# One transfer for all parameters, and q's second half projected ahead of a layer's first scores

## The diff under test

The four parameter tensors (group norm weight and shift, q/k/v biases, output biases) are laid side by side on the host in one array of 128 rows of 40 floats. One transfer on SyncE's queue, behind the eight of x and ahead of the first weights, brings it in; the four transfers that ScalarE issued are gone. The tiles of before are views of the one that it fills. And the projection of q's second half for the first pair of heads, `("q", 0, 1)`, moves from behind the first scores of a layer to in front of them, on TensorE and on ScalarE, in both layers.

```diff
-FIRST_K, FIRST_Q, SECOND_K = ("k", 0, 0), ("q", 0, 0), ("k", 0, 1)
-
-BETWEEN = [("q", 0, 1), ("v", 0, 0)]
+FIRST_K, FIRST_Q, SECOND_K, SECOND_Q = ("k", 0, 0), ("q", 0, 0), ("k", 0, 1), ("q", 0, 1)
+
+BETWEEN = [("v", 0, 0)]
...
-        bias = sb("bias", [P, LAYERS * PAIRS, 3])
-        gnw = sb("gnw", [P, KC])
-        gnb = sb("gnb", [P, KC])
+        per_partition = sb("per_partition", [P, LAYERS * PAIRS * 3 + (2 + LAYERS) * KC])
+        ends = [0, LAYERS * PAIRS * 3]
+        for count in (KC, KC, LAYERS * KC):
+            ends.append(ends[-1] + count)
+        bias = per_partition[:, ends[0]:ends[1]].rearrange("p (t j) -> p t j", j=3)
+        gnw = per_partition[:, ends[1]:ends[2]]
+        gnb = per_partition[:, ends[2]:ends[3]]
+        obias = per_partition[:, ends[3]:ends[4]].rearrange("p (l c) -> p l c", l=LAYERS)
...
@@ sync
             for c in range(KC):
                 for half in range(2):
                     sp.dma_start(acc[:, c, halves[half]], x[c * P:(c + 1) * P, halves[half]]).then_inc(acc_ready[c], 16)
+            sp.dma_start(per_partition[:], pm[:, :]).then_inc(params, 16)
             for n, (kind, pair) in enumerate(FIRST_W):
...
@@ tensor
-            for key in (FIRST_K, FIRST_Q, SECOND_K):
+            for key in (FIRST_K, FIRST_Q, SECOND_K, SECOND_Q):
                 run(0, key)
             for layer in range(LAYERS):
                 scores(layer, 0)
...
                 if layer + 1 < LAYERS:
-                    for key in (FIRST_K, FIRST_Q, SECOND_K):
+                    for key in (FIRST_K, FIRST_Q, SECOND_K, SECOND_Q):
                         run(layer + 1, key)
...
@@ scalar
-            act.wait_ge(acc_ready[0], 32)
-            act.dma_start(gnw[:], gn[0]).then_inc(params, 16)
-            act.dma_start(gnb[:], gn[1]).then_inc(params, 16)
-            act.dma_start(bias[:], b.rearrange("t p j -> p t j")).then_inc(params, 16)
-            act.dma_start(obias[:], pb.rearrange("l p c -> p l c")).then_inc(params, 16)
...
-            for key in (FIRST_K, FIRST_Q, SECOND_K):
+            for key in (FIRST_K, FIRST_Q, SECOND_K, SECOND_Q):
                 take(0, key)
...
@@ vector
-            dve.wait_ge(params, 64)
+            dve.wait_ge(params, 16)
             coefficients()
```

More of the change, by code:

```diff
@@ L73, in group_banks @@
 def group_banks():
-    order = [(0, ("norm", "mean")), (0, ("norm", "var")), (0, FIRST_K), (0, FIRST_Q), (0, SECOND_K)]
+    order = [(0, ("norm", "mean")), (0, ("norm", "var")), (0, FIRST_K), (0, FIRST_Q), (0, SECOND_K), (0, SECOND_Q)]
     for layer in range(LAYERS):
@@ L80, in group_banks, with build @@
         if layer + 1 < LAYERS:
-            order += [(layer + 1, FIRST_K), (layer + 1, FIRST_Q), (layer + 1, SECOND_K)]
+            order += [(layer + 1, FIRST_K), (layer + 1, FIRST_Q), (layer + 1, SECOND_K), (layer + 1, SECOND_Q)]
     return {key: n % 2 for n, key in enumerate(found for found in order if found[1][0] != "turn")}
-def build(nc, x, w, b, gn, pb, y):
+def build(nc, x, w, pm, y):
     C, T = x.shape
@@ L118, in build @@
         averager = sb("averager", [P, P])
-        bias = sb("bias", [P, LAYERS * PAIRS, 3])
-        gnw = sb("gnw", [P, KC])
-        gnb = sb("gnb", [P, KC])
+        per_partition = sb("per_partition", [P, LAYERS * PAIRS * 3 + (2 + LAYERS) * KC])
[6 more added lines that the diff above has]
+        obias = per_partition[:, ends[3]:ends[4]].rearrange("p (l c) -> p l c", l=LAYERS)
         oscale = sb("oscale", [P, LAYERS])
-        obias = sb("obias", [P, LAYERS, KC])
         stats = sb("stats", [P, KC, 2, 6])
@@ L665, in coefficients @@
                 dve.wait_ge(rstd_ready, 1)
-                nc.vector.tensor_tensor(coef_a[:], rstd[:], gnw[:], ALU.mult).then_inc(dve_own, 1)
+                nc.vector.tensor_tensor(coef_a[:], rstd[:], gnw, ALU.mult).then_inc(dve_own, 1)
                 last_step()
@@ L669, in coefficients @@
                 last_step()
-                own(nc.vector.tensor_tensor(coef_b[:], gnb[:], coef_b[:], ALU.subtract))
+                own(nc.vector.tensor_tensor(coef_b[:], gnb, coef_b[:], ALU.subtract))
                 dve.sem_inc(coef_ready, 1)
@@ L854, in lay_channels @@
         return np.asarray(v).reshape(C // P, P).T
+    biases = np.concatenate([lay_bias(L0_conv_qkv_b), lay_bias(L1_conv_b_qkv)])
     arrays = {
         "w": np.concatenate([lay_in(np.asarray(L0_conv_qkv_w).T, np.asarray(L0_conv_proj_w).T), lay_in(L1_conv_w_qkv, L1_conv_w_proj)]),
-        "b": np.concatenate([lay_bias(L0_conv_qkv_b), lay_bias(L1_conv_b_qkv)]),
-        "gn": np.stack([lay_channels(L0_conv_gn_w), lay_channels(L0_conv_gn_b)]),
-        "pb": np.stack([lay_channels(L0_conv_proj_b), lay_channels(L1_conv_b_proj)]),
+        "pm": np.concatenate([biases.transpose(1, 0, 2).reshape(P, -1), lay_channels(L0_conv_gn_w), lay_channels(L0_conv_gn_b),
+                              lay_channels(L0_conv_proj_b), lay_channels(L1_conv_b_proj)], 1),
     }
```

## The program it belongs to

```python
# layer 0, x2 is (512, 1024) per image, 8 heads of 64 channels
xn  = group_norm(x2, 32 groups, eps=1e-6) * gn_w + gn_b
qkv = qkv_w @ xn + qkv_b
w   = softmax((q * s).T @ (k * s))          # s = 64 ** -0.25, 1024 x 1024 per head
h   = proj_w @ (w @ v) + proj_b
x   = (x2 + h) / sqrt(2)
# layer 1, no norm
qkv = x.T @ w_qkv + b_qkv
x   = x + (softmax(q @ k.T / 8) @ v) @ w_proj + b_proj
```

## The kernel as it stood

| | before |
|---|---|
| time, median of 3 | 487.72 us |
| time of the profiled execution | 487.11 us |
| its span, slowest core (core 3) | 485.4 us |
| spans of the 8 cores | 481.9 to 485.4 us |
| granted TensorE clock of the cores | 0.990 to 0.996 |
| PE busy | 447.1 us (92%) |
| DVE busy | 368.1 us (76%) |
| ACT busy | 252.6 us (52%) |
| POOL busy | 214.2 us (44%) |
| DMA queue q1 (issued by SyncE) | 26784 packets, 68.71 MB |
| DMA queue q10 (issued by ScalarE) | 5344 packets, 6.84 MB |

### Profiler output for the unedited kernel

The page is one execution under the profiler, slowest core; times in us unless marked ns, Lnnn a source line. Parts: engine busy times, 40 slices in busy tenths (PEclk is TensorE's granted clock), DMA queues, the critical chain, the costliest instruction groups (busy, mean ns, idle before and its releaser), DMA issues. The chain is left out here.

```text
span 485.4 us, 8499 instructions; the slowest of 8 cores (481.9 to 485.4 us)
## 1 busy us (share of the span) xinstructions
PE 447.1 (92%) x2756; PEld 293.7 (61%) x2756; DVE 368.1 (76%) x502; ACT 252.6 (52%) x437; POOL 214.2 (44%) x205
## 2 busy tenths in 40 slices
PE   0389999999999999988999999999999999988995
PEld 0267767665666656544876776765566665644584
DVE  3555776888888868888765577688888886889842
ACT  1536565555646545554543556555564654555554
POOL 1033455545544644654332345554553453346511
PEclk9999999999999999988999999999999999999999
DMA  7400576997878888878700057789788775777863
GB/s 196 108 1 1 145 184 171 207 207 171 204 182 185 177 190 191 203 184 195 163 2 2 18 143 193 176 189 212 185 200 185 174 194 129 168 182 182 190 161 123
DMA packets 32171, 76.08 MB, mean 157 GB/s; under 512 B 10112, under 2 KB 11136, under 8 KB 32128
## 3 DMA queue, kind: packets, MB, share of 16 engines
q1 hardware_dynamic: 26784, 68.71, 59.5%
q10 hardware_dynamic: 5344, 6.84, 6.7%
HBM read 10.51 MB, written 2.10 MB: 26 GB/s over the span
## 5 line engine op out<-in xcount | busy, mean ns | idle before, releaser
L772 POOL TENSOR_SCALAR probs<-probs,row_inv 128x1024 f32<-128x1024 f32 x120 | 134.8, 1123 | 202.2 <-POOLq L771 101.2
L575 DVE TENSOR_REDUCE neg_max<-ps_scores 128x1 f32<-128x1024 f32 x128 | 154.9, 1212 | 78.5 <-DVEq L574 78.0
L453 ACT ACTIVATE probs<-ps_scores,neg_max 128x1024 f32<-128x1024 f32 x120 | 134.3, 1119 | 135.0 <-ACTq L449 134.1
L591 DVE STREAM_TRANSPOSE probs_blocks<-probs 128x1024 f32<-128x1024 f32 x120 | 146.9, 1224 | 0.0
L343 PE MATMUL ps_scores<-k_heads,q_heads 64*128 64x512 f32 x512 | 129.9, 626 | 10.0 <-ACT probs L453 7.4
L374 PE MATMUL ps_small<-probs_t,v_pixels 128*64 128x256 f32 x1024 | 117.1, 382 | 1.8 <-issue 1.0
L374 PEld LDWEIGHTS ps_small<-probs_t,v_pixels 128*64 128x64 f32 x1024 | 73.1, 137 | 36.4 <-issue 2.3
L343 PEld LDWEIGHTS ps_scores<-k_heads,q_heads 64*128 64x128 f32 x512 | 44.7, 188 | 60.3 <-issue 44.4
L389 PEld LDWEIGHTS ps_small<-o_hi,w_o 128*128 128x128 f32 x256 | 44.1, 190 | 36.3 <-issue 36.0
L389 PE MATMUL ps_small<-o_hi,w_o 128*128 128x256 f32 x256 | 61.4, 304 | 1.1 <-PEq L283 1.1
L311 PE MATMUL ps_small<-xs,w_k 128*128 128x512 f32 x192 | 49.5, 409 | 4.3 <-DVE xs L675 3.5
(11 more groups left out here) (63 smaller groups left out, 229.6 us busy)
## 6 DMA issues: line engine op xcount, KB each, us to landing
probs_t<-probs_blocks SPq DMA_DIRECT2D x480, 128.0 KB, 2.7
w_stage<-w ACTq DMA_DIRECT2D x26, 256.0 KB, 4.4
acc<-x SPq DMA_DIRECT2D x8, 256.0 KB, 5.7
probs_t<-w SPq DMA_DIRECT2D x4, 256.0 KB, 10.1
y<-acc SPq DMA_DIRECT2D x4, 256.0 KB, 2.6
y<-acc SPq DMA_DIRECT2D x8, 128.0 KB, 2.0
w_stage<-w SPq DMA_DIRECT2D x2, 256.0 KB, 10.2
gnw<-gn ACTq DMA_DIRECT2D x1, 2.0 KB, 7.2
```

What stands on the lines that cost most here:

```text
L453: nc.scalar.activation(probs_of(layer, u), ps_s[n % SLOTS][:], ACT.Exp, bias=neg_max[:, u % 2:u % 2 + 1], accum_out=row_sum[:, u % 2:u % 2 ...
L575: nc.vector.tensor_reduce(neg_max[:, u % 2:u % 2 + 1], ps_s[(2 * layer * STEPS + u) % SLOTS][:], AX_X, ALU.max, negate=True).then_inc(max_ ...
L591: done = nc.vector.transpose(blocks[g % 3][:, :, :, u % 2, u // 2 % 2, :].rearrange("p t c i -> p c t i"), probs_of(layer, u).rearrange("p ...
L772: nc.gpsimd.tensor_scalar(probs_of(layer, u), probs_of(layer, u), row_inv[:, u % 8:u % 8 + 1], 1.0, ALU.mult, ALU.mult).then_inc(probs_rea ...
```

## A guess before measuring

The prediction took TensorE to bound the kernel where the change acts. From 487.7 us it took 1.7 us for the filled waits and 0.7 us for the parameters, giving 485.3 us, range 483.9 to 486.7 us.

## Timing with the edit

Change in run time: -0.53%.

The kernel takes 485.67 us (median of 6 runs, 483.79 to 486.31), against 487.96 us before (6 runs, 486.93 to 488.33). The ratio is 0.9947 with a 95% interval of 0.9923 to 0.9971, so the change makes the kernel faster by 0.5%, 2.3 us by the medians. The forecast of 485.3 us was 0.4 us too low.

What follows compares the result with a forecast made beforehand.

Steps and rivals of the forecast that it cites:

- The filled wait: Before each layer's first scores: q's second half covers TensorE's 0.86 us wait in both layers, 1.7 us in all.
- The later exponentials: Behind each layer's first scores: maxima and exponentials come about 2 us later, with some 0.4 us of slack remaining.
- slack at the third scores: Third exponential ended at 45.6 us, third scores started at 46.0; some 0.4 us should remain.
- the way to a slower kernel: Later exponentials hold up second or third scores by 2 us in each layer, giving 489.3 us; chance of slower 0.04.
- The parameters: Ahead of the group norm coefficients: one transfer behind x; core 3, the slowest, gains only if x lands sooner; 0.7 us.
- the 1.0 us of a core that had waited for the parameters: Core 0, ahead of the coefficients: a transfer right behind x lands well before the wait's end, giving about 1.0 us.
- the tiny packets: Parameter packets on ScalarE's queue: perhaps 1.2 us of its 3.1 us on each engine, half ahead of x's end.
- The clock: Slowest core's time is set by its granted clock rather than its start, which could hide part of the gain.

## Review

### Why the prediction was right

The main cause of the gain is the wait that is now filled. Before, TensorE stood still for 0.86 us in each layer, since the first scores read the second half of k, which ScalarE had yet to empty from PSUM; now q's second half is projected in that time. It accounts for about 1.9 us of the 2.7 us by which the mean core became shorter, and the earlier parameters for about 0.8 us.

**The filled wait: right, a little larger.** The forecast was 0.86 us in each layer, 1.7 us in all. The stretch that holds it became 1.00 us shorter in layer 0 and 0.96 us in layer 1. With only the order of q changed, the wait was gone in both layers and the stretch of layer 1 was 0.94 us shorter on the four cores of an undisturbed clock; with only the parameters changed, the wait was 0.86 us as before. The extra 0.1 us comes with the order itself. By the starts of the rows, the instruction behind k's second half came 3.75 us after it before and comes 2.72 us after it now, which is 1.03 us and not 0.86 us (the row itself says 2.88 us, as the ends of TensorE's rows are modelled). Part of it is lost again, as the v projection behind the scores takes 3.06 us until the next instruction where it had taken 2.96 us. In layer 0, core 3 alone had 0.36 us of another kind to lose before, told below. With a v projection in q's place, layer 1's stretch was 0.89 us shorter on the same four cores, so it is the filling that counts, not q.

**The later exponentials: right at the third scores, and a closer place left out.** The forecast was 0.4 us of slack at the third scores. In the kernel after, the third exponential ended at 43.12 us and the scores started at 43.51 us. The stretches of 211 and 215 us behind the two starts changed by 0.03 us together, so nothing is paid back, and the way to a slower kernel (the exponentials hold up the second or third scores) did not come about. But the forecast looked only at the third scores. The second ones need the first exponential, and there the slack fell from 3.2 us to 0.4 us, because q's second half no longer stands between the two. Before, core 3, first exponential and second scores; then the same two after, core 4:

```profile
36.75 1.12 ACT L453 ACTIVATE probs<-ps_scores,neg_max 128x1024 f32<-128x1024 f32 x1 [3.53 <-ACTq L449]
41.03 1.99 PE L343 MATMUL ps_scores<-k_heads,q_heads 64*128 64x512 f32 x8
```

```profile
37.02 1.11 ACT L459 ACTIVATE probs<-ps_scores,neg_max 128x1024 f32<-128x1024 f32 x1 [2.59 <-ACTq L455]
38.52 1.99 PE L349 MATMUL ps_scores<-k_heads,q_heads 64*128 64x512 f32 x8
```

How much of the 0.4 us is real can be estimated from the kernel with a v projection ahead in place of q's second half. There the second scores did wait for the first exponential: it ended at 39.64 us and their weight load started at 39.95 us, 0.31 us later. By that, an estimate, some 0.1 us is left in the kernel after (0.39 less 0.31), at the second scores as at the third. In that other kernel the wait came about because q's projection, which then stands between the first and the second scores, is shorter than v's (2.86 us and 3.06 us from start to start, in the kernels before and after). So this order has no room for a shorter projection between the first two scores.

**The parameters: close in size, in part by luck.** The prediction took core 3 as the slowest core and gave it 0.7 us, from x landing sooner alone; the 1.0 us of a core that had waited for the parameters stood outside the sum. But the slowest core is another one in each execution: it was core 3 in the profile before, and cores 4, 0, 2, 0, 0 and 6 in the six executions after. So the start of every core counts, and the mean over the cores tells more than core 3 does. It is 0.8 us: between the kernels with four transfers (20.30 us, and 20.56, 20.20 and 19.92 us in runs with only the order changed) and those with one behind x (19.48, 19.33 and 19.43 us). By the traces it has two parts. Packing takes the parameters off the path: with the packed transfer issued by ScalarE no core waited for them, and the mean was 19.80 us, 0.45 us under the mean of the four-transfer kernels. And behind x on x's own queue x lands a little sooner: the statistics, which end with x, were complete at 12.8 us on average, not at 13.1 us as with four transfers, or 13.2 us with the packed one from ScalarE. How the 0.8 us divides stays open. The packed transfer from ScalarE has one profile only, and its spans, put at an equal clock, were 0.2 us above those of the kernel before (standard error 0.2), where its earlier start would give 0.5 us less.

**The terms beneath it.** The prediction put the tiny packets at 1.2 us of each engine's time, half of it ahead of x's end, and took 0.7 us from that for x's gain. The trace of the kernel with four transfers, up to 20 us, has 1600 packets on ScalarE's queue at 4.5%, which is 0.9 us of each engine, and x gains 0.3 us on average. So the term in the sum was more than twice too large for what it named, and what made up for it is the release of the cores that had waited for the parameters, five of eight before. On core 3 the statistics were complete 1.45 us earlier, at 12.77 in place of 14.22 us, but that is mostly one late landing: no other core of that profile was later than 13.66 us.

On core 3 before, the four transfers landed 7.2 to 12.3 us behind their issue; the single one of the same 20 KB takes 7.0 to 7.4 us on the eight cores after. The Trainium skill, "DMA: Bandwidth & Descriptors", section "Rules for kernel authors", says to coalesce many small transfers into a large one, since under 64 KB one pays mostly overhead. The traces agree: the same bytes in 144 packets, in place of 1600, land sooner, on ScalarE's queue too (6.8 to 8.3 us), and TensorE's start follows.

The Trainium skill, "DMA: Bandwidth & Descriptors", section "Issuing engines are not separate DMA queues", says that transfers started by ScalarE, SyncE or GpSimd interleave on the same 16 engines. The statistics at 13.22 us, with the packed transfer issued by ScalarE, go with it, in one profile; with the transfer behind x they were complete at 12.74 to 12.90 us in three.

**The clock.** The prediction named the granted clock of the slowest core as what could hide part of the gain. The mean span fell by 2.7 us, the slowest one of the profiled executions by only 1.4 us: the slowest core had a clock of 0.992 before and 0.983 after. The medians, over six executions each, give 2.3 us, and the ratio allows for 1.4 to 3.8 us.

On the chip of the experiments the clock took the filled wait back on some cores. With q's second half ahead alone, the granted clock on each of cores 0 to 3 fell from 1.00 to 0.81 just ahead of layer 0's first scores, in both profiles, and the stretch took 19.77 to 20.01 us; in the three profiles that left the wait in, it stayed at 1.00 there and the stretch took 19.87 to 20.43 us. On cores 4 to 7, and on all eight cores in the two profiles of the measured result, it was 1.00 in this stretch. So the gain measured here is that of cores whose clock holds.

The parts were not timed alone on a steady chip. Their prices rest on the stretches of the traces and on the spans of four cores corrected for their clock (0.8 us for the parameters, 1.9 us for q); without that correction these cores show 0.0 us for the parameters and 0.8 us for q, at mean clocks 0.002 to 0.004 lower.

### What to carry to other kernels

Where the bounding engine waits for another to empty its last result, put in front something of its own that is already due and reads nothing of it; but look first for how much later the chain behind it may start, and whether what is put in front has its inputs (the v projection, whose weights came late, cost more in layer 0 than it covered). Look at the granted clock of every core behind the place that you fill: where it falls, the filled wait may give nothing. In the head of a kernel, bring small parameters in as one transfer of whole rows, on the queue of the large input and behind it. And where the slowest core changes from execution to execution, sum over the stretches of all cores, not over those of the core that happened to be slowest in the one profile.

### What the runs showed of the hardware

In the experiments, cores 0 to 3 kept a granted clock of 1.00 from layer 0's first k matmul to its second scores where the wait was left in; with q's second half ahead it fell to 0.81 for 5 to 7 us, on all four cores in both profiles. TensorE had run from 24 to 26 us on without a gap when it fell; where the wait was left in, it had stood still for 0.86 us at about 31 us. At 0.81 the first scores took 2.39 us in place of 1.99 us, and the v projection 3.3 to 3.5 us in place of 3.0 to 3.1 us. In layer 1 the clock of these cores fell in kernels with the wait and without it, and there the filled wait still paid: among the cores where it fell, the stretch took 16.85 to 17.01 us with q ahead and 17.43 to 17.60 us with the wait. Why these cores were granted less than the others was not tried.

The first projection starts at half the later pace, and the granted clock does not show it. Its first nine matmuls take 4.2 us, 0.47 us each, where twelve of the next projections take 2.88 us, 0.24 us each, and the granted clock in the records is 1.00 in both. The three that follow the nine take 1.07 us on most cores and up to 1.62 us on others. The timelines of PE on cores 6 and 5, with the parameter transfer alone:

```profile
19.19 4.25 PE L317 MATMUL ps_small<-xs,w_k 128*128 128x512 f32 x9 [3.51 <-DVE xs L676]
23.87 1.62 PE L317 MATMUL ps_small<-xs,w_k 128*128 128x512 f32 x3 [0.44 <-PEq L313]
...
19.44 4.24 PE L317 MATMUL ps_small<-xs,w_k 128*128 128x512 f32 x9 [3.51 <-DVE xs L676]
24.12 1.07 PE L317 MATMUL ps_small<-xs,w_k 128*128 128x512 f32 x3 [0.44 <-PEq L313]
```

Core 3 before had the long three too (1.47 us, and 0.36 us more to the second step's scores than the other seven), and none of the eight cores in the profile after. What decides it wasn't tried.

The granted clock weighs more than the whole change: in the six executions after, cores with a clock of at least 0.997 have a mean span of 478.7 us, and those between 0.975 and 0.985 one of 484.1 us.
